# Cross-attention and quantised FFN on one core: host-side transposes with a folded LayerNorm, key differences under one mask per bank, keys placed by DMA

**Profiler page.** One profiled execution on the slowest core, in us unless ns is written; L12 is line 12 of the kernel. 1 busy time (PEld: TensorE's weight loads), 2 busy tenths in 40 slices (PEclk: granted clock), 3 DMA queues, 4 the chain that ended last, 5 costly groups with the idle time before them and its releaser, 6 DMA issues.

```text
span 177.5 us, 2905 instructions
## 1 busy us (share of the span) xinstructions
PE 152.6 (86%) x926; PEld 83.6 (47%) x929; DVE 136.9 (77%) x341; ACT 101.8 (57%) x176; POOL 90.7 (51%) x177
## 2 busy tenths in 40 slices
PE   4786888999999999999997999989857595898572
PEld 0565525445455555564534455444434154475451
DVE  1697897965985988989979985936389979889922
ACT  2312668743763563564563476367775779599750
POOL 3652835429449518792491600401054896889710
PEclk9999999999999999999999999999999879699999
DMA  5789970000000000000000000000000000010011
GB/s 170 110 277 349 357 296 4 0 4 0 4 2 2 0 6 0 0 2 2 4 2 0 0 6 0 0 2 6 0 0 0 0 2 0 21 44 30 30 59 59
DMA packets 7678, 8.19 MB, mean 46 GB/s; under 512 B 1136, under 2 KB 7280, under 8 KB 7664
## 3 DMA queue, kind: packets, MB, share of 16 engines
q1 hardware_dynamic: 7232, 7.62, 13.8%
q10 hardware_dynamic: 432, 0.39, 0.7%
HBM read 6.90 MB, written 1.05 MB: 45 GB/s over the span
## 4 chain that ended last, share of the span: by engine, by line
PE 57%; DVE 22%; ACT 7%; issue 6%; POOL 5%; DMA 2%; DVEq 0%; POOLq 0%; ACTq 0%
PE ps_pv L966 8%; PE ps_max L939 7%; PE ps_exp L952 7%; PE ps_exp L953 6%; PE ps_max L940 6%; PE ps_b L926 4%; DVE wg_raw L787 3%; PE ps_max L1072 3%; PE ps_a L876 2%; PE ps_exp L1074 2%; DVE xn L714 2%; DVE xn L629 2%; DVE hmx L794 2%; DMA X<-in_x 2%; PE ps_b L1094 2%
## 5 line engine op out<-in xcount | busy, mean ns | idle before, releaser
L497 ACT ACTIVATE PT<-ps_exp 128x512 f32<-128x512 f32 x64 | 37.9, 595 | 27.8 <-PE ps_exp L953 27.8
L663 DVE TENSOR_REDUCE mx<-ps_max 128x4 f32<-128x512 f32 x64 | 43.0, 686 | 11.0 <-PE ps_max L940 10.4
L939 PE MATMUL ps_max<-mask_q,id_b 128*128 128x512 bf16 x64 | 24.5, 383 | 1.7 <-DVE mx L663 1.7
L952 PE MATMUL ps_exp<-mask_k,id_b 128*128 128x512 bf16 x64 | 24.3, 380 | 0.1
L953 PE MATMUL ps_exp<-QA,KZ 128*128 128x512 f16 x64 | 24.3, 379 | 0.0
L940 PE MATMUL ps_max<-KZ,QA 128*128 128x512 f16 x64 | 24.3, 379 | 0.0
L378 POOL TENSOR_SCALAR var<-mv 128x1 f32<-128x1 f32 x8 | 1.8, 223 | 35.7 <-DVE mv L709 35.7
L444 POOL TENSOR_TENSOR wu_raw<-wg_raw,lnw_bc 128x1024 f32<-128x1024 f32 (+1 forms) x8 | 17.8, 2223 | 2.8 <-DVE wg_raw L787 2.8
L966 PE MATMUL ps_pv<-PT,V 128*32 128x512 f32 x128 | 17.0, 605 | 0.5 <-ACT PT L497 0.5
L1072 PE MATMUL ps_max<-wgT,xqT 128*128 128x512 bf16 x29 | 10.6, 445 | 5.9 <-DVE wg_raw L787 5.7
L939 PEld LDWEIGHTS ps_max<-mask_q,id_b 128*128 128x128 bf16 x64 | 6.3, 98 | 15.8 <-issue 6.3
(11 more groups left out here) (168 smaller groups left out, 343.3 us busy)
## 6 DMA issues: line engine op xcount, KB each, us to landing
wg_raw<-in_L_ffn_w_gate SPq DMA_DIRECT2D x1, 1024.0 KB, 10.2
wu_raw<-in_L_ffn_w_up SPq DMA_DIRECT2D x1, 1024.0 KB, 11.7
wd_raw<-in_L_ffn_w_down SPq DMA_DIRECT2D x1, 1024.0 KB, 11.4
out<-Y SPq DMA_DIRECT2D x8, 128.0 KB, 1.7
X<-in_x SPq DMA_DIRECT2D x1, 768.0 KB, 8.4
C<-in_ctx SPq DMA_DIRECT2D x1, 768.0 KB, 10.2
lnw_bc<-in_L_ffn_ln_weight SPq DMA_DIRECT2D x1, 512.0 KB, 9.8
X<-in_x SPq DMA_DIRECT2D x2, 128.0 KB, 3.3
```

The costliest lines, as they stand in the source:

```text
L497: a.activation(PT[:, e % 8, :], ps_exp[:, e % 2, :], ACT.Exp, scale=SC).then_inc(exp_done, 1)
L663: v.reduce_max(mx[:, b % 2, :, pl], ps_max[:, n % 2, :].rearrange("p (j k) -> p j k", j=NJ), AX_X).then_inc(max_read, 1)
L939: mm(dst, id_b[:, :], mask_q[:, b, :].unsqueeze(1).to_broadcast([P, NJ, P]), start=True, stop=False)
L952: mm(dst, id_b[:, :], mask_k[:, b, :].unsqueeze(1).to_broadcast([P, NR, P]), start=True, stop=False)
```

**Starting point.**

| | us |
|---|---|
| timed, median of 3 runs | 182.51 |
| timed, lowest and highest | 180.11, 182.92 |
| span of the profiled execution | 177.5 |
| first score matmul starts | 17.9 |
| last exponential's value matmuls end, about | 126.9 |

**Computes.**

```python
x = x + xattn(layernorm(x), ctx, causal_mask, padding_mask, Wq, bq, Wk, bk, Wv, bv, Wo, bo)
x = x + ffn(layernorm(x), w_gate, w_up, w_down, ln_weight)

# xattn
q = X @ Wq.T + bq;  k = ctx @ Wk.T + bk;  v = ctx @ Wv.T + bv     # (b, g, r, q, d) and (b, g, k, d)
scores = einsum('bgrqd,bgkd->bgrqk', q, k) / sqrt(8)
scores = where(causal_mask | padding_mask, -inf, scores)
out = softmax(scores) @ v
return out @ Wo.T + bo

# ffn
h = silu(bit_linear(x, w_gate)) * bit_linear(x, w_up)
return bit_linear(rms_norm(h, ln_weight), w_down)

def bit_linear(x, w):                        # activations to 8 bits, weights to -1, 0, 1
    sx = 127 / clip(max(|x|, axis=-1), 1e-5)
    sw = 1 / clip(mean(|w|), 1e-5)
    return (round(x * sx) / sx) @ (clip(round(w * sw), -1, 1) / sw).T
```

**Change tried.**

- The host lays out x and ctx transposed beside x, the projection and FFN weights transposed, and the output projection with its columns permuted, so that the kernel transposes none of them. Ternary weights are quantised in place of their transposes (rounded on ScalarE, clipped and shifted on GpSimd).
- The first LayerNorm isn't applied to x: the mean is taken out of the query weights (a column sum by matmul, then wqT - colsum/256), and the factor 1/sigma is applied where q leaves its bank.
- In the exponential banks the mask and group 0 of scores are written once per batch and half; groups 1 to 3 are added to the same bank with keys "next minus this". Order of groups is j outer, h inner; the values' matmuls of a batch follow after its last two exponentials; PT holds 16 banks.
- KZ has nine column blocks instead of four. Keys (twice) and their negatives are prepared in kS and brought to their diagonal rows by four DMAs per batch.
- The maxima are transposed as float32 and scaled by ScalarE; quantised activations are transposed as float16 codes.

```diff
-            for j in range(NJ):
-                rows = slice(Q * j, Q * j + Q)
-                last = v.tensor_copy(KZ[rows, f % NBUF, :, j, :], bank[rows, :]...)      # VectorE
+                v.tensor_copy(kS[:, f % 2, :, 0:2, :], a_h[:, 0:NHH * P]....to_broadcast([P, NHH, 2, P])).then_inc(a_free, 1)
+            def evac_k(f):                                                            # ScalarE
+                act.wait_ge(a_free, a_use("kt", f) + 1)
+                a.activation(kS[:, f % 2, :, 2, :], kS[:, f % 2, :, 0, :], ACT.Copy, scale=-1.0).then_inc(k_neg, 1)
+            def place_k(f):                                                           # SyncE's queue
+                sp.wait_ge(a_free, a_use("kt", f) + 1)
+                sp.wait_ge(k_neg, f + 1)
+                if f >= NBUF:
+                    sp.wait_ge(exp_full, 8 * (f - NBUF) + 8)
+                for j in range(NJ):
+                    rows = slice(Q * j, Q * j + Q)
+                    sp.dma_start(KZ[rows, f % NBUF, :, 2 * j:2 * j + 3, :], kS[rows, f % 2, :, :, :]).then_inc(k_land[f % 2], 16)
+            for b in range(B):
+                sp.wait_ge(b_free, b_use("m", b) + 1)
+                sp.dma_start(QA[MROW:P:Q, b % NBUF, :, :], mT[:, b % 2, :]).then_inc(m_land[b % 2], 16)
+                if b + 2 < B:
+                    place_k(b + 2)
...
             def exp_scores(e):
-                h, j = gi // NJ, gi % NJ
+                h, j = gi % 2, gi // 2
...
-                mm(dst, id_b[:, :], mask_k[:, b, :].unsqueeze(1).to_broadcast([P, NR, P]), start=True, stop=False)
-                mm(dst, KZ[:, bf, h, j, :], QA[:, bf, NR * h:NR * h + NR, :]..., start=False, stop=True).then_inc(exp_full, 1)
+                if j == 0:
+                    mm(dst, id_b[:, :], mask_k[:, b, :].unsqueeze(1).to_broadcast([P, NR, P]), start=True, stop=False)
+                    mm(dst, KZ[:, bf, h, 1, :], queries, start=False, stop=True).then_inc(exp_full, 1)
+                else:
+                    mm(dst, KZ[:, bf, h, 2 * j, :], queries, start=False, stop=True, skip_group_check=True).then_inc(exp_full, 1)
...
             def pv(u):
-                pe.wait_ge(exp_done, 4 * u + 4)
+                pe.wait_ge(exp_done, 8 * b + 7 + h)
...
-                if (e - 1) % 4 == 3 and 0 <= e - 1 < 8 * B:
-                    pv((e - 1) // 4)
+                if 0 <= e - 1 < 8 * B and (e - 1) % 8 >= 6:
+                    pv(2 * ((e - 1) // 8) + (e - 1) % 8 - 6)
...
+            def centre_wq():
+                v.scalar_tensor_tensor(wqT[:, :, :], ps_max[:, 0, 0:H]..., -1.0 / H, wq_in[:, :, :], ALU.mult, ALU.add).then_inc(wq_ready, 1)
+            v.memset(KZ_f, 0.0).then_inc(kz_clear, 1)           # nine blocks, before: four, in two halves
+            v.memset(V_f, 0.0).then_inc(vz, 1)                  # before: on GpSimd
+            stats_x(0)
+            centre_wq()
...
+                v.tensor_tensor(KV[:, f, :, :, 0:HD], ps_a[:, H:H + P]..., bias, ALU.add)
+                v.scalar_tensor_tensor(qf[:, f % 2, :], ps_a[:, 0:H], rs1[:, f:f + 1], bias_bc[:, 0:H], ALU.mult, ALU.add).then_inc(a_free, 1)
...
-                after(v.tensor_scalar(xy[:, b % 2, :], y, rsx[:, b:b + 1], ROUND, ALU.mult, ALU.add))
-                v.tensor_scalar(xq[:, b, :], xy[:, b % 2, :], ROUND, None, ALU.subtract).then_inc(xq_ready, 1)
+                v.tensor_scalar(xy[:, b % 2, :], y, rsx[:, b:b + 1], ROUND + CODE, ALU.mult, ALU.add).then_inc(xy_ready, 1)
...
-            def clip_w(n):                                       # VectorE, 1024 columns a part, 6 parts
-            def evac_wT(n):                                      # VectorE and ScalarE, from 48 transposes
+            def round_w(n):                                      # ScalarE
+                a.activation(wraw(n), wraw(n), ACT.Copy, scale=wscale[:, n // 2:n // 2 + 1], bias=ROUND).then_inc(w_round, 1)
+            def clip_w(n):                                       # GpSimd
+                g.tensor_scalar(wraw(n), wraw(n), ROUND - 1.0, ROUND + 1.0, ALU.max, ALU.min).then_inc(w_clip, 1)
+                g.tensor_scalar(wquant(n), wraw(n), 1.0, -ROUND, ALU.mult, ALU.add).then_inc(w_quant, 1)
...
-            for o in range(KB):
-                for k in range(KB):
-                    last = T.transpose(ps_max[:, 0, H * k + P * o:H * k + P * o + P], wq_raw[:, o, P * k:P * k + P], id_f[:, :])
-            def xc_T(f):                                         # four float32 transposes per batch
-            def ternary_T(m):                                    # six times eight transposes
+            for k in range(KB):
+                last = mm(ps_max[:, 0, 0:H], ones_f[:, :], wq_in[:, k, :], start=(k == 0), stop=(k == KB - 1))
```

More of the change, by code:

```diff
@@ L38 @@
 MSCALE = 256.0
+CODE = 16896.0
 ROUND = 12582912.0
+STEP, ZERO = 512.0, -1536.0
 LN_EPS, RMS_EPS, QEPS = 1e-5, 1e-6, 1e-5
@@ L73, in xattn_ffn @@
         X = sb("X", [P, B, H], F32)
[L74 to L83, removed]
+        XT = sb("XT", [P, B, KB, P], F32)
+        CT = sb("CT", [P, B, KB, P], F32)
+        wq_in = sb("wq_in", [P, KB, H], F32)
+        wqT = sb("wqT", [P, KB, H], F32)
+        woT = sb("woT", [P, KB, H], F32)
+        wkvT = sb("wkvT", [P, KB, P], F32)
+        wg_raw = sb("wg_raw", [P, KB * I], F32)
+        wu_raw = sb("wu_raw", [P, KB * I], F32)
+        wd_raw = sb("wd_raw", [P, IB * H], F32)
+        bias_bc = sb("bias_bc", [P, 2 * H + P], F32)
         lnw_bc = sb("lnw_bc", [P, I], F32)
-        causal_u8 = sb("causal_u8", [P, P], U8)
-        pad_u8 = sb("pad_u8", [B, P], U8)
+        causal_u8 = sb("causal_u8", [P, 2, P], U8)
         padrow_u8 = sb("padrow_u8", [P, B, P], U8)
+        padcol_u8 = sb("padcol_u8", [P, B], U8)
         id_f = sb("id_f", [P, P], F32)
@@ L155, in xattn_ffn, with codes @@
         sm = sb("sm", [P, B, 8], F32)
[L156 to L161, removed]
+        Y = CT[:, :, :, :].rearrange("p b k s -> p b (k s)")
+        hh_, hw, hy = (raw[:, :].rearrange("p (n i) -> p n i", n=2) for raw in (wg_raw, wu_raw, wd_raw))
+        def codes(words):
+            return words.bitcast(F16)[:, 0::2]
+        in_x0, in_x1, in_x = sem("in_x0"), sem("in_x1"), sem("in_x")
+        in_xt0, in_xt1, in_xt = sem("in_xt0"), sem("in_xt1"), sem("in_xt")
+        in_ct0, in_ct1, in_ct = sem("in_ct0"), sem("in_ct1"), sem("in_ct")
+        in_wq, in_wkv, in_wo, in_bias, in_mask = (sem(n) for n in ("in_wq", "in_wkv", "in_wo", "in_bias", "in_mask"))
         in_ffn = [sem(f"in_ffn{n}") for n in range(3)]
@@ L212, in xattn_ffn @@
         out_done = sem("out_done")
-        SLOTS = range(-2, B + 4)
-        b_use = {("xc", 1): 0, ("kt", 0): 1, ("proj", 1): 2, ("kt", 1): 3}
+        SLOTS = range(-1, B + 4)
+        A_AT, B_AT = {}, {}
         for t in SLOTS:
-            for kind, b in (("m", t - 1), ("at", t - 3), ("o", t - 3), ("n", t - 2)):
+            for i, kind, b in ((0, "proj", t + 1), (2, "kt", t + 1), (4, "xq", t - 4), (6, "qt", t + 1)):
                 if 0 <= b < B:
-                    b_use[kind, b] = len(b_use)
@@ L226, in xattn_ffn @@
[L226 to L231, removed]
+                    A_AT[t, i] = (kind, b)
@@ L232, in xattn_ffn, with b_use @@
+            for i, kind, b in ((0, "m", t - 1), (2, "at", t - 3), (5, "o", t - 3), (7, "n", t - 2)):
+                if 0 <= b < B:
+                    B_AT[t, i] = (kind, b)
         a_uses = {use: n for n, (_, use) in enumerate(sorted(A_AT.items()))}
-        FRONT_AT = {**A_AT, **B_AT}
+        b_uses = {use: n for n, (_, use) in enumerate(sorted(B_AT.items()))}
         def a_use(kind, f):
             return a_uses[kind, f]
[L238 to L241, removed]
+        def b_use(kind, f):
+            return b_uses[kind, f]
@@ L244, in xattn_ffn @@
         WP = 1024
[L245 to L257, removed]
+        NWP = 6
+        W_ROUND = {(t, i): n for n, (t, i) in enumerate(((2, 3), (2, 7), (3, 3), (3, 7), (4, 3), (4, 7)))}
@@ L261, in xattn_ffn, with wraw, wquant @@
+        W_CLIP = {(t, i): n for n, (t, i) in enumerate(((2, 5), (3, 1), (3, 5), (4, 1), (4, 5), (5, 1)))}
+        ABS_STEP = {(0, 5): 0, (0, 7): 1, (1, 1): 2}
+        WSUM_SLOT = 2
+        def wraw(n):
+            k, c = divmod(n, 2)
+            return (wg_raw, wu_raw, wd_raw)[k][:, WP * c:WP * c + WP]
+        def wquant(n):
+            k, c = divmod(n, 2)
+            return (wgT, wuT, wdT)[k][:, :, :].rearrange("p a b -> p (a b)")[:, WP * c:WP * c + WP]
         STEPS = [(t, i) for t in SLOTS for i in range(8)]
@@ L264, in xattn_ffn @@
         CUTS = [LAST_EXP, (B + 2, 2), (B + 2, 5), (B + 2, 7), STEPS[-1]]
-        QUANT_STEP = {(b + 4, 1) if b != B - 2 else (B + 1, 7): b for b in range(B)}
-        XQ_STEP = {(B, 6): 0, (B + 1, 0): 1}
+        QUANT_STEP = {(b + 4, 1): b for b in range(B)}
         PERIODS = range(B + 4)
@@ L404, in step @@
-                if i == 3 and 1 <= f < B:
-                    split_q(f, 0)
-                    split_q(f, 1)
```

(139 more changed lines are left out.)

521 lines of the change are left out of this document (197 added, 324 removed).

**Predicted.** TensorE was taken to bound attention, VectorE close behind, and elementwise engines the tail. Batches -10, ternary transposes -3, tail -2, head -1 gave -16 us, 1 back for bunched value matmuls: 182.5 - 15 = 167.5 us, range 160 to 176.

**Effect.** Run time went up by 6.8%.

| | before | changed |
|---|---|---|
| timed median, us | 181.88 (4 runs) | 192.82 (4 runs) |
| lowest and highest, us | 180.11, 182.92 | 192.02, 196.01 |
| ratio to before | | 1.068, 95% interval 1.060 to 1.076 |
| span of the profiled execution, us | 177.5 | 193.8 |

The change makes the kernel slower by 6.8%. The profiled execution of the changed kernel is a slow one, 196.01 us at a mean granted clock of 0.885 where the other three took 192.0 to 193.1 us at 0.911 to 0.928, and so is that of the kernel with both corrections further down (182.28 us, where the median is 180.68).

The account below looks back on a forecast made before the run.

Parts of the forecast that it names:

- the clip that leaves it: VectorE, attention: weight clip leaves with key copies, second quantisation pass and normalised input; about 2 us less, near 10 us busy.
- 12.0 us per batch: Attention stage: TensorE and VectorE both nearly full, waiting for each other through two score banks; 12.0 us per batch, not 11.5.
- The head: Before the first scores: loses weight transposes, gains larger VectorE clears, a column sum and key placement by DMA; -1 us.
- The tail: Feed-forward tail, 51.7 us, bounded by elementwise engines: ScalarE's copies of quantised inputs and small VectorE steps leave; -2 us.
- The masks: TensorE, attention: six of eight key-mask matmuls per batch removed at 0.22 us each, together 1.3 us per batch.
- 11.5 us of TensorE's time per batch: Attention stage: TensorE's 13.2 us per batch falls to some 11.5 without six mask matmuls and the input transposes.
- the 3 us forecast for the ternary transposes: After 100 us: 48 ternary transposes and the ScalarE copies they wait for leave the chain; -3 us.
- The gain per batch: Attention stage: 13.2 us per batch becomes 12.0, counted over eight batches as -10 us.
- The way to a slower kernel: Four key DMAs per batch land late behind the maxima's DMA; each batch waits 2 to 3 us, about 187 us; slower: 0.04.

Follow-up runs that it names:

- the kernel with both corrections: Weight clip back on VectorE and FFN weight loads held until the first keys have landed, against the changed kernel: 180.68 us, ratio to before 1.000.
- the corrected kernel: Changed kernel with clip on VectorE, FFN weights held, and the last batch's quantised transpose and copy moved behind batch 4's FFN: 176.21 us, ratio to before 0.975.

**Why the prediction was wrong.**

Forecast was 167.5 us, a gain of 15; measured were 192.8 us against 181.9, a loss of 10.9. The main cause is work that the change moved, which the forecast counted only where it left and not where it arrived: above all the clip of the ternary weights, 0.68 us a piece on VectorE and 3.64 us on GpSimd, and 6.8 us of the kernel's time.

1. **The weight clip on GpSimd was never charged; this is the largest single cause.** The forecast credited VectorE with the clip that leaves it and took 12.0 us per batch for TensorE and VectorE alone. On GpSimd each of the six clips takes 3.64 us instead of 0.68, 21.8 us in all, and the splits of the next q and k wait behind them: GpSimd was busy for 27.3 of 30.2 us in batches 4 and 5. With the clip alone back on VectorE the kernel took 186.0 us, 6.8 less, and batches 2 to 6 came 11.7 to 12.3 us apart. So from batch 2 on the 12.0 us were right, for a kernel that the change was not.

2. **The head was taken for 1 us better and was 7.0 us worse.** The forecast named the key placement by DMA ahead of the first scores but priced it at next to nothing there. The first placement was issued together with the loads of 3.5 MB of FFN weights, and its last DMA took 9.5 us to land. With the weight loads held until the first keys had landed it took 2.3 us, the first row maximum came at 18.2 us instead of 25.5, and the kernel took 188.8 us, 4.0 less than changed; the second placement then met the loads and took up to 4.4 us. The Trainium skill, in "DMA: Bandwidth & Descriptors", section "Issuing engines are not separate DMA queues", says that DMAs issued by different engines run on the same 16 DMA engines and interleave; by it the loads on ScalarE's queue delay keys on SyncE's, and the trace agrees (9.5 against 2.0 us). With clip and weights both corrected, 180.7 us, level with before.

3. **The tail was taken for 2 us better and was 7.0 us longer.** The forecast counted ScalarE's copies of the quantised inputs and small VectorE steps as gone from it. Of the copies that of the last batch was still there, with its transpose now ahead of FFN matmuls that could have run: TensorE stood for 8.5 us in front of batch 4's FFN. Moving transpose and copy behind that FFN brought the kernel from 180.7 to 176.2 us, with the tail at 45.9 us against 44.9 before. So even then the tail gained nothing. Two of the small steps had not gone but moved to GpSimd, which took 0.28 and 0.26 us for them instead of 0.20 and 0.20, eight times each; in the corrected kernel the chain of the tail is on GpSimd for 27.5 of 48.5 us, before for 1.9 of 51.7. It is the mistake of the clip once more, but no run put these steps back, so that what they cost is not shown.

4. **The masks were the right mechanism, over-sized by a third or more.** Six mask matmuls less per batch were put at 0.22 us each, 1.3 us per batch. Put back into the kernel with all three corrections they cost 6.7 us over 48, 0.14 us each, or 0.11 if only the attention stage is counted. The forecast of 11.5 us of TensorE's time per batch came out: 23.07 us for two. The attention stage from batch 2 to its last maximum went from 75.7 to 68.7 us in the corrected kernel, -7.0 for six batches where 12.0 us per batch promised -7.2; part of it, 2.0 us in the last batch, may belong to the 3 us forecast for the ternary transposes, which no run separates. In the changed kernel the stage stayed at 76.4.

5. **The gain per batch was counted for all eight.** It was read from batches 4 and 5, 13.2 us each. Batches 0 and 1 took only 8.1 and 10.3 us before, and with all three corrections they took 12.2 and 9.4: 3.2 us more where 2.4 us less were counted. That is 5.6 of the 8.7 us by which even the corrected kernel, 176.2 us, lies above the forecast; most of the rest is the tail. The keys of batch 1 stand in the chain there, but placing the first two batches' keys without DMA gave 176.7 us, so that the cause stays open.

6. **The way to a slower kernel was the wrong one.** It had every batch wait 2 to 3 us for its keys, 187 us. Only the first two placements were waited for (13.3 us together, 11.6 of them for the first); of the other six most DMAs landed in 2.0 us and none took over 3.7, in the shadow of other work. Its chance, 0.04, rested on this one path, while GpSimd's load and the tail's order weren't looked at.

**What to carry to other kernels.**

When work moves from one engine to another, price it on the engine where it arrives, with a row for that very operation, and look at what stands behind it in that engine's order: here 0.7 us saved on an engine that had room for it cost 3.6 us on the one that feeds the next batch. For a transfer that gates the first real work, hold the bulk loads until it has landed; to be issued 0.2 us ahead of them was not enough here. The 7 us that the first batch won by it shrank to 4, because the next batch's transfer met the loads instead. A transpose slipped into an in-order queue belongs just ahead of its own consumer, not ahead of work that could run already. And a gain per batch read in the steady middle says nothing about the first batches.

**What the runs showed of the hardware.**

- On GpSimd a two-operation tensor-scalar over 128x1024 float32 costs by its operations: mult and add 1.04 to 1.25 us, max and min 3.64 us (all six alike within 10 ns); VectorE takes 0.66 to 0.78 us for the latter. The types are not the reason: mult and add in place, float32 to float32 like the clip, took 1.12 to 1.25 us in the kernel before. The Trainium skill, "GPSIMD Engine Reference", section "Engine selection", calls one-input elementwise work on GpSimd roughly line-rate. The mult and add may pass for that with 1.04 us; max and min do not, at 5.3 times VectorE's time, and the measurement decides.
- After TensorE had been idle for 11.6 us in the changed kernel, the granted clock was 0.50 (1.2 GHz) from 26 to 29 us, and four projection matmuls took 1.71 us; from 36 to 38 us it was 1.00 (2.4 GHz), and the same four took 0.88 us. With the weights held and the clip on VectorE the four after the first keys took 1.71 us as well, so the long wait alone does not account for it.
- A DMA of 48 KB of keys from SBUF to SBUF landed in 2.0 us from its issue in most cases, in 9.5 us while 3.5 MB of weights were being loaded on another engine's queue.
- One VectorE operation over 128x256 float32, the normalisation ahead of the quantisation, took 404 to 414 ns in five of eight places in the changed kernel, 0.60 us in one, and 1.83 and 1.94 us in the tail. Each of the two slow ones starts while GpSimd multiplies 128x1024; for one of them the timeline has:

```profile
156.66 2.34 POOL L389 TENSOR_TENSOR wu_raw<-wg_raw,lnw_bc 128x1024 f32<-128x1024 f32 x1
...
157.32 1.83 DVE L625 TENSOR_SCALAR xn<-X,mv,rs 128x256 f32<-128x256 f32 x1
```

  They end close together (159.00 and 159.15). That the one held up the other is only argued; no run separated them.
